# Attention's output stage: residual and bias as matmuls, the norm read from PSUM, and mask work moved between engines

**Trace summary.** One profiled execution on the slowest core, in us unless ns is written; L12 is line 12 of the kernel. 1 busy time (PEld: TensorE's weight loads), 2 busy tenths in 40 slices (PEclk: granted clock), 3 DMA queues, 4 the chain that ended last, 5 costly groups with the idle time before them and its releaser, 6 DMA issues.

```text
span 270.4 us, 4651 instructions; the slowest of 8 cores (267.7 to 270.4 us)
## 1 busy us (share of the span) xinstructions
PE 230.8 (85%) x1678; PEld 175.1 (65%) x1678; DVE 196.6 (73%) x496; ACT 159.4 (59%) x279; POOL 40.3 (15%) x69
## 2 busy tenths in 40 slices
PE   7889998899986977988959989996899988689883
PEld 7644223344533956878839978874788876479873
DVE  1798899989998878999559997301944324399963
ACT  2278796899647544976745866365012133459893
POOL 2500950000010230023210133100000000001211
PEclk9999999999999599999998999999599999999999
DMA  6896342134000000000000000000000000000001
GB/s 124 245 325 199 140 158 78 25 133 158 0 2 1 0 4 0 0 4 0 4 0 0 2 0 1 2 0 0 0 2 0 0 0 1 0 4 0 22 19 39
DMA packets 4758, 11.44 MB, mean 42 GB/s; under 512 B 384, under 2 KB 2432, under 8 KB 4608
## 3 DMA queue, kind: packets, MB, share of 16 engines
q1 hardware_dynamic: 4736, 11.16, 13.7%
HBM read 10.63 MB, written 0.52 MB: 41 GB/s over the span
## 4 chain that ended last, share of the span: by engine, by line
PE 41%; DVE 31%; issue 15%; ACT 10%; POOL 1%; DVEq 0%; POOLq 0%; ACTq 0%
PE psum L673 11%; DVE gat_y L273 9%; DVE att_wt L1132 4%; DVE gat_t L289 4%; ACT att_wt L1030 3%; PE psum L960 3%; PE psum L426 3%; PE psum L537 3%; PE psum L1000 2%; PE psum L983 2%; PE psum L927 2%; PE psum L988 2%; PE psum L520 1%; PE psum L403 1%; PE psum L233 1%
## 5 line engine op out<-in xcount | busy, mean ns | idle before, releaser
L1132 DVE SCALAR_TENSOR_TENSOR att_wt<-att_wt,clip_high 128x1024 f32<-128x1024 f32 x32 | 40.1, 1296 | 2.8 <-ACT att_wt L1030 2.6
L1030 ACT ACTIVATE att_wt<-psum,bounds 128x1024 f32<-128x1024 f32 x32 | 34.0, 1116 | 5.7 <-PE psum L960 5.6
L673 PE MATMUL psum<-fc_H,clip_high 128*128 128x257 f32 x128 | 31.7, 407 | 3.4 <-DVE clip_high L571 3.4
L403 PE MATMUL psum<-ident,gat_pr 128*128 128x128 f32 x192 | 25.8, 277 | 7.8 <-ACT gat_pr L352 7.8
L426 PE MATMUL psum<-gat_H,gat_prT 128*128 128x128 f32 x256 | 31.9, 278 | 0.1
L673 PEld LDWEIGHTS psum<-fc_H,clip_high 128*128 128x128 f32 x128 | 26.0, 206 | 7.9 <-issue 3.7
L136 POOL TENSOR_TENSOR ln_rstd<-ln_var_eps,minus_half 128x1 f32<-128x1 f32 (+2 forms) x21 | 18.6, 887 | 82.6 <-DVE ln_var_eps L123 82.5
L426 PEld LDWEIGHTS psum<-gat_H,gat_prT 128*128 128x128 f32 x256 | 29.9, 192 | 0.7 <-ACT gat_prT L359 0.2
L403 PEld LDWEIGHTS psum<-ident,gat_pr 128*128 128x128 f32 x192 | 20.9, 141 | 11.2 <-ACT gat_pr L352 11.1
L352 ACT ACTIVATE gat_pr<-gat_t,gat_shift 128x1024 f32<-128x1024 f32 x16 | 18.4, 1149 | 15.7 <-DVE gat_shift L293 8.5
L359 ACT ACTIVATE gat_prT<-psum 128x1024 f32<-128x1024 f32 x24 | 24.2, 1007 | 0.0
(11 more groups left out here) (163 smaller groups left out, 413.2 us busy)
## 6 DMA issues: line engine op xcount, KB each, us to landing
adj<-in_adjT SPq DMA_DIRECT2D x8, 512.0 KB, 8.1
adj<-in_adj SPq DMA_DIRECT2D x8, 512.0 KB, 3.3
later<-in_later SPq DMA_DIRECT2D x1, 1420.0 KB, 14.5
x<-in_x SPq DMA_DIRECT2D x2, 256.0 KB, 3.4
out_x<-x SPq DMA_DIRECT2D x4, 128.0 KB, 1.8
first<-in_first SPq DMA_DIRECT2D x1, 257.0 KB, 5.2
```

Source lines behind the costliest of these rows:

```text
L403: last = pe.transpose(self.turned(t)[:, j * P:(j + 1) * P], self.m["pr"][:, t % 3, j * P:(j + 1) * P], self.w["ident"])
L673: last = pe.matmul(self.acc(t), self.prT[:, j, t * P:(t + 1) * P], self.H[:, j, 1:W2 + 2], start=(j == 0), stop=(j == NT - 1))
L1030: act.activation(self.wt[:, u % WT_RING, 2 * p:2 * p + 2, :], self.scores[:, 2 * p:2 * p + 2, :], ACT.Exp, bias=self.w["minus_clip"][:], s ...
L1132: dve.scalar_tensor_tensor(out=wt, in0=wt, scalar=LOWEST_WEIGHT, in1=high, op0=ALU.max, op1=ALU.min).then_inc(self.wt_made, 1)
```

**Timings so far.**

- median of 3 runs: 271.97 us (271.83 to 272.43)
- the profiled execution's own time: 272.24 us
- its span, slowest core (0): 270.4 us (cores 267.7 to 270.4)
- PE busy: 230.8 us, 85%
- DVE busy: 196.6 us, 73%
- ACT busy: 159.4 us, 59%
- POOL busy: 40.3 us, 15%
- chain that ended last, by engine: PE 41%, DVE 31%, issue 15%, ACT 10%

**Task.**

```
def _L0_gnn_ref(x, adj_matrix, Wq, bq, Wk, bk, Wv, bv, Wo, bo, gamma, beta):
    q = (x @ Wq.T + bq).reshape(B, N, H, Dh).transpose(0, 2, 1, 3)    # k, v alike; kc, vc in 8 chunks of 128
    scores = jnp.einsum('bhnd,bhjcd->bhnjc', q, kc) / jnp.sqrt(jnp.asarray(Dh, dtype=q.dtype))
    scores = jnp.clip(scores, -10.0, 10.0)
    scores = jnp.where(mask == 0, jnp.asarray(-10.0, scores.dtype), scores)
    attn = jax.nn.softmax(scores, axis=-1)                            # within a chunk
    ctx = jnp.einsum('bhnjc,bhjcd->bhnd', attn, vc)                   # summed over the chunks
    out = ctx @ Wo.T + bo
    out = out + x
    mu = jnp.mean(out, axis=-1, keepdims=True)
    var = jnp.mean(jnp.square(out - mu), axis=-1, keepdims=True)
    return (out - mu) * jax.lax.rsqrt(var + EPS) * gamma + beta

h = jnp.maximum(_layernorm(x, axis=-1), 0.0)
x = x + _L0_gnn_ref(h, adj, ...)
h = jnp.maximum(_layernorm(x, axis=-1), 0.0)
x = x + _L1_gnn_ref(h, adj, ...)     # and so on for layers 2 and 3
```

**Modification.**

- In the output projection of the second half of the rows, DVE no longer adds `hb`. PE adds the residual (hT against the identity) and the bias (a row of ones against bo) into the same PSUM tile, two more matmuls per row tile, four tiles. The norm reads PSUM.
- The last piece is projected from four sources instead of three, since the DVE addition of unit (3, 1) is dropped. Sources 0 and 1 run before job `O` of the piece ahead of it, 2 and 3 behind.
- `xb` is made by DVE at unit 3, in place of the second half of `hb`, and no longer by POOL.
- The first four `nbias` conversions come at units 12 to 15 instead of 8 to 11.
- Two pairs of `R` jobs of the first group come half a unit later.
- The next norm's y of tiles 4 and 5 is scaled by ACT instead of DVE, behind `gat1`'s first two pairs. Eight warming transposes are added behind the last projection, and those inside `gat1`'s preparation no longer wait for the norm.

```
-NBIAS_AT = 8
+CONSTS = 8
+NBIAS_AT = 12
...
             if g == 0:
                 self.at[u + 1] += [("rows", g, 0)]
-                self.late[u + 1] += [("R", g, 0), ("R", g, 1)]
-                self.at[u + 2] += [("R", g, 2), ("R", g, 3)]
+                self.at[u + 2] += [("R", g, 0), ("R", g, 1)]
+                self.late[u + 2] += [("R", g, 2), ("R", g, 3)]
                 continue
...
-ADDS = [7, 10, 11]
+ADDS = [7, 10]
...
+    def z(self, t):
+
+        if t < HALF_TILES:
+            return self.hb[:, t, :]
+        if t < NT - LAST:
+            return self.res(("O", 1, 0))[:, (t - HALF_TILES) * P:(t - HALF_TILES + 1) * P]
+        return self.scores[:, t - (NT - LAST), 0:F]
...
+    def tensor_residual(self, pe, t):
+
+        pe.matmul(self.z(t), self.hT[:, t * P:(t + 1) * P], self.w["ident"], start=True, stop=False)
+        pe.matmul(self.z(t), self.ones[:], self.w["later"][0:1, LATER["bo"]], start=False, stop=False)
...
             for t in range(width // P):
+                if k > 0:
+                    self.tensor_residual(pe, start // P + t)
                 for s in range(HALF // width):
                     at = s * width + t * P
                     last = pe.matmul(dst[:, t * P:(t + 1) * P], self.total[:, k, at:at + P], w["later"][:, LATER["wo"]],
-                                     start=(s == 0), stop=((s + 1) * width == HALF))
+                                     start=(k == 0 and s == 0), stop=((s + 1) * width == HALF))
...
         if source == 0:
             pe.wait_ge(self.exp_made, 2 * UNITS)
-            pe.wait_ge(self.added, ADDS[2])
-            rows = self.total[:, 0, :]
-        else:
-            self.wait_used(pe, ("R", 4, source - 1))
-            rows = self.part[:, part_number(4, source - 1) % PARTS, :]
+            pe.wait_ge(self.consts_made, CONSTS)
+        self.wait_used(pe, ("R", 3 + source // 2, source % 2))
+        rows = self.total[:, 0, :] if source == 0 else self.part[:, part_number(3 + source // 2, source % 2) % PARTS, :]
         for t in range(LAST):
+            if source == 0:
+                self.tensor_residual(pe, NT - LAST + t)
...
             for j in self.jobs.late[u]:
+                if j == ("O", 1, 0):
+                    for source in range(2):
+                        self.tensor_last_O(pe, source)
                 self.tensor_job(pe, j)
-        for source in range(3):
+        for source in range(2, 4):
             self.tensor_last_O(pe, source)
+        self.wait_used(pe, ("rows", 4, 0))
+        for _ in range(WARM):
+            pe.transpose(self.psum[:, 7, 0:P], self.w["ident"], self.w["ident"])
...
+    def vector_xb(self, dve):
+        beta = self.w["later"][:, LATER["beta"]].rearrange("p (o f) -> p o f", o=1).broadcast_to([P, NT, F])
+        dve.tensor_tensor(self.xb[:], self.x[:], beta, ALU.add).then_inc(self.xb_made, 1)
...
-            if u in (2, 3):
-                self.vector_hb(dve, u - 2)
+            if u == 2:
+                self.vector_hb(dve, 0)
+            if u == 3:
+                self.vector_xb(dve)
...
         job("R", 4, 1)
-        self.vector_add(dve, 3, 1)
         for t in range(HALF_TILES):
             self.vector_x(dve, t)
         next_norm.vector_statistics(dve, 0, HALF_TILES)
-        job("O", 1, 0)
         z_norm.vector_statistics(dve, second[0], second[-1] + 1)
         next_norm.vector_minus_mr(dve, 0, HALF_TILES)
         for t in second:
             self.vector_centre(dve, t)
-        for t in third:
-            dve.wait_ge(self.O_done, t - third[0] + 1)
-            dve.tensor_tensor(self.z[:, t, :], self.scores[:, t - third[0], 0:F], self.hb[:, t, :],
-                              ALU.add).then_inc(self.z_made, 1)
         z_norm.vector_statistics(dve, third[0], NT)
...
-        for t in range(HALF_TILES, NT):
+        next_norm.vector_minus_mr(dve, second[0], second[-1] + 1)
+        for t in third:
             next_norm.vector_scale(dve, t)
...
-        pool.wait_ge(w["later_here"], 16)
-        pool.tensor_tensor(self.xb[:], self.x[:],
-                           w["later"][:, LATER["beta"]].rearrange("p (o f) -> p o f", o=1).broadcast_to([P, NT, F]),
-                           ALU.add).then_inc(self.xb_made, 1)
...
+            for t in range(HALF_TILES, NT - LAST):
+                norm1.scalar_relu_scale(act, t)
             for p in range(2):
                 gat1.scalar_H(act, p)
...
-            pe.wait_ge(norm1.mv_made, NT - 2)
             for _ in range(WARM):
-                pe.transpose(psum[:, 1, 0:P], w["ident"], w["ident"])
+                pe.transpose(psum[:, 7, 0:P], w["ident"], w["ident"])
```

More of the change, by code:

```diff
@@ L162, in wait_y, with __init__, vector_stats @@
             eng.wait_ge(self.y_made, tiles - self.by_act)
+class ZNorm(Norm):
+    def __init__(self, c, tag, att, x, x_ready, ctx):
+        super().__init__(c, tag, x, None, x_ready, ctx)
+        self.att = att
+    def vector_stats(self, dve, t):
+        self.att.wait_z(dve, t)
+        dve.bn_stats(self.stats[:, t, :], self.att.z(t)).then_inc(self.stats_made, 1)
 class Gat:
@@ L809, in __init__ @@
         self.hb = sb("hb", [P, NT, F])
+        self.ones = sb("ones", [1, P])
         self.xb = sb("xb", [P, NT, F])
@@ L821, in __init__ @@
         self.part = sb("part", [P, PARTS, HALF])
-        self.z = self.hb
         self.first_exp = sb("first_exp", [P, 1])
@@ L845, in __init__, with wait_z @@
         self.work_used = [c.sem(f"{tag}_work_used{b}") for b in range(8)]
-        self.z_norm = Norm(c, f"{tag}_z", self.z, None, self.z_made, tmp)
+        self.z_norm = ZNorm(c, f"{tag}_z", self, self.hb, self.z_made, tmp)
     def res(self, job):
         return self.psum[:, self.jobs.bank(job), :]
+    def z(self, t):
[4 more added lines that the diff above has]
+        return self.scores[:, t - (NT - LAST), 0:F]
+    def wait_z(self, eng, t):
+        if t < HALF_TILES:
+            eng.wait_ge(self.z_made, t + 1)
+        elif t < NT - LAST:
+            eng.wait_ge(self.work_full, self.jobs.full(("O", 1, 0)))
+        else:
+            eng.wait_ge(self.O_done, t - (NT - LAST) + 1)
+    def tensor_residual(self, pe, t):
+        pe.matmul(self.z(t), self.hT[:, t * P:(t + 1) * P], self.w["ident"], start=True, stop=False)
+        pe.matmul(self.z(t), self.ones[:], self.w["later"][0:1, LATER["bo"]], start=False, stop=False)
     def wait_used(self, eng, job):
@@ L927, in tensor_last_O @@
                 mm = pe.matmul(self.scores[:, t, 0:F], rows[:, at:at + P], self.w["later"][:, LATER["wo"]],
-                               start=(source == 0 and s == 0), stop=(source == 2 and s == 1))
-            if source == 2:
+                               start=False, stop=(source == 3 and s == 1))
+            if source == 3:
                 mm.then_inc(self.O_done, 1)
@@ L1079, in scalar @@
     def scalar(self, act, next_norm):
-        act.wait_ge(self.consts_made, 7)
+        act.wait_ge(self.consts_made, CONSTS)
         act.activation(self.first_exp[:], self.w["minus1"][:], ACT.Exp)
@@ L1156, in vector_job @@
             self.vector_split(dve, k)
+        elif kind == "O" and k == 1:
+            return
         elif kind == "R":
@@ L1173, in vector_job @@
             dve.wait_ge(self.hb_made, k + 1)
-            dve.tensor_tensor(self.z[:, tiles, :], rows[:, 0:width // P, :], self.hb[:, tiles, :],
+            dve.tensor_tensor(self.hb[:, tiles, :], rows[:, 0:width // P, :], self.hb[:, tiles, :],
                               ALU.add).then_inc(self.z_made, width // P)
@@ L1211, in vector_hb @@
                                  op1=ALU.add).then_inc(self.hb_made, 1)
+    def vector_xb(self, dve):
+        beta = self.w["later"][:, LATER["beta"]].rearrange("p (o f) -> p o f", o=1).broadcast_to([P, NT, F])
+        dve.tensor_tensor(self.xb[:], self.x[:], beta, ALU.add).then_inc(self.xb_made, 1)
     def vector_centre(self, dve, t):
         dve.wait_ge(self.z_norm.mv_made, t + 1)
-        dve.scalar_tensor_tensor(out=self.z[:, t, :], in0=self.z[:, t, :], scalar=self.z_norm.mv[:, t, 0:1],
+        dve.scalar_tensor_tensor(out=self.hb[:, t, :], in0=self.z(t), scalar=self.z_norm.mv[:, t, 0:1],
                                  in1=self.w["later"][:, LATER["gamma"]], op0=ALU.subtract,
                                  op1=ALU.mult).then_inc(self.zg_made, 1)
+        if t == NT - LAST - 1:
+            dve.wait_ge(self.zg_made, t + 1)
+            dve.sem_inc(self.work_used[self.jobs.bank(("O", 1, 0))], 1)
     def vector_x(self, dve, t):
@@ L1222, in vector_x @@
         dve.wait_ge(self.zg_made, t + 1)
-        dve.scalar_tensor_tensor(out=self.x[:, t, :], in0=self.z[:, t, :], scalar=self.z_norm.rstd[:, t:t + 1],
+        dve.scalar_tensor_tensor(out=self.x[:, t, :], in0=self.hb[:, t, :], scalar=self.z_norm.rstd[:, t:t + 1],
                                  in1=self.xb[:, t, :], op0=ALU.mult, op1=ALU.add).then_inc(self.x_out, 1)
@@ L1313, in gpsimd @@
```

(5 more changed lines are left out.)

**Outcome.** Change in run time: -0.39%.

The changed kernel took 270.9 us (median of 7 runs, 270.46 to 271.2) against 271.97 us (7 runs, 271.34 to 272.43): 0.9961 of the time before, 95% interval 0.9949 to 0.9973, 1.07 us faster. The forecast was 271.5 us. Five of the 70 runs of the experiments further down took 284 to 291 us, and the medians given there include them while the ratios leave them out.

A forecast was written before the change was run, and what follows sets the result against it. DVE was taken to bound the attention units, with ACT equally full at units 8 to 11, and a dependent chain the tail; 271.97 − 2.0 (front) + 1.6 (tail) gave about 271.5 us, range 270.0 to 273.1.

The forecast's parts named there:

- Two clips lost 2.2 us beside GpSimd's instruction for x plus beta: Front: two clips took 4.53 us beside POOL's xb, against 2.35 elsewhere; moving xb to DVE nets 1.6 us.
- the 0.6 us of hb: Front: DVE work on hb that the change removes, counted as 0.6 us gained within the net 1.6 us.
- The mask conversions leave the units where ACT was full: Front: conversions move to where ACT was busy 5.76 of 12 us, freeing units 8 to 11; perhaps 0.4 us more.
- the 2.0 us of the sum: Front: total gain claimed ahead of the tail, 1.6 us from xb and hb plus 0.4 us from mask conversions.
- The clock falls to the 1.2 GHz level at the same place: Tail: some 38 of 56 projection records run slow, PE ends 1.85 us later; tail loses about 1.6 us.
- allowed a few tenths: Tail: the added warming transposes and ACT's later y were to cost a few tenths of a us at most.
- The rival: Tail: 1.2 GHz through all 56 records, gat1's first pairs slip, about 273.2 us; slower given 0.32 overall.

**Why the prediction was right in its direction, and what it mis-sized.**

The kernel was forecast 0.5 us faster and became 1.07 us faster. **The main cause is that the attention units end earlier.** From the clips of unit 4 (the VectorE instructions that clip and mask its weights) to the last clips, a core that ran undisturbed took 46.14 us before and 44.78 us after, 1.36 us less. About 0.9 us of it is what was left, at the last clips, of the time that VectorE had lost beside a GpSimd instruction, and 0.50 us comes from moving mask conversions out of a stretch where ScalarE (ACT) was full. Shown by a run: the kernel before with only the changes ahead of the tail made, and the tail left as it was, ran the same 44.78 us and took 270.34 us, 0.9942 of the time before (0.9922 to 0.9962), while the whole change gave 0.9961 (0.9949 to 0.9973). The tail is the stretch from the last clips to the first long instruction of the next layer.

1. *Two clips lost 2.2 us beside GpSimd's instruction for x plus beta; moving it to VectorE and dropping half of hb gains 1.6 us.* The contention was real: the pair took 4.53 us before and 2.34 us after, and the way from unit 4's to unit 5's clips did shrink by 1.66 us (5.49 to 3.83 us). The step that failed is the passing on of that gain to the end, and what was not passed on is the 0.6 us of hb. With x plus beta moved alone, in the kernel before, unit 5's clips ended 1.05 us sooner (4.44 us behind unit 4's) and the last clips 0.92 us sooner. With half of hb dropped as well, and conversions and R jobs (the matmuls that spread the softmax reciprocals, and the products made from them) as before, it was 1.66 us at unit 5 and 0.93 us at the last clips: VectorE waited 0.64 us for ACT two units on. The page "SBUF — State Buffer" of the Trainium skill, section "Who interferes with whom", says that a VectorE instruction with two SBUF inputs contends with a GpSimd instruction that reads SBUF; the clip reads two SBUF operands, and this case's 4.53 against 2.34 us agrees.

2. *The mask conversions leave the units where ACT was full: perhaps 0.4 us.* Right. With the R jobs (see 1) as before the change, the units took 45.21 us with the conversions early and 44.71 us with them late, 0.50 us. ACT was busy 10.00 of 10 us from 50 us on in the first and 7.92 in the second.

3. *The R jobs that moved were given no term.* With x plus beta on VectorE they cost 0.07 us (44.71 against 44.78). With it on GpSimd they saved 0.44 us (45.29 against 44.85). So moving x plus beta and moving the R jobs are alternatives: either brings the units to about 44.8 us once the masks are late, both bring no more. Putting x plus beta back on GpSimd in the changed kernel cost only 0.07 us there (44.85 against 44.78), though the pair of clips beside it again took 4.42 us. This is why the front gave 1.36 us (0.93 + 0.50 − 0.07) and not the 2.0 us of the sum.

4. *The clock falls to the 1.2 GHz level at the same place, 56 matmul records end PE's work 1.85 us later, and the tail loses 1.6 us.* This step failed twice. First, the clock did not fall: the granted clock was 1.00 from 86 to 94 us on every core after the change, where the slowest core had 0.57 before. In the profiles of the kernels with the old tail 22 of 24 cores showed a dip between 86 and 104 us, in those of the five kernels with the whole new tail none of 40. Second, the end of PE's work set the old tail only where the clock was down through the projection, as on core 0. At full clock PE was done 11.9 us behind the last clips, but VectorE reached the last tiles at 13.3 us and began their norm at 13.7 us. The new projection ends at 14.3 us, and the norm begins there, so PE's end came 2.4 us later and the path grew by only 0.67 us. From there on to the next layer's first long instruction both take 8.0 us. The eight transposes behind the projection, allowed a few tenths, cost nothing: without them the tail was the same 22.34 to 22.37 us.

5. *The rival: 1.2 GHz through all records, 273.2 us.* It did not occur in any of 48 cores with the longer projection. Its price lay just above the forecast's own upper bound of 273.1 us. The page "TensorE: Matmul & The Clock Gate" of the Trainium skill, section "What's actually happening", says that the throttled state is the default and that activity releases it. The traces agree in part: PE was busy 2.76 of 4 us from 86 to 90 us on the slowest core before, with 0.57 granted, and 4.00 of 4 us after, with 1.00; but another core before was busy 2.69 of the same 4 us with 1.00 granted. What in the new tail keeps the clock up was not isolated: without the eight transposes seven of eight cores still held it, and the eighth fell to 0.65 from 94 to 98 us.

6. *Behind the tail nothing was expected.* The first graph layer became 0.28 us shorter with the new tail (37.74 against 38.02 us), though its code is unchanged; the reason is open.

The sum, then: 1.36 us won in front, 0.67 us lost in the tail and 0.28 us won in the first graph layer give 0.97 us on a core at full clock. On the four of eight cores that had paid about 1 us for a dip before (22.7 us of tail instead of 21.7) it is about 2.0 us. On the cores whose granted clock was 0.88 from 20 to 34 us only 0.46 us was won in front, and the sum is 0.1 us. The measured 1.07 us is near the first of these, but it is not derived from them: the time is that of whichever core is slowest, and the stretch behind the tail varied by 2.8 us from core to core before and 2.1 us after, with the clock there. How much the absent dips gave was not isolated. That the forecast came within 0.6 us of the measured time is in part luck: it took 0.6 us too much in front and 0.9 us too much loss in the tail (1.6 against 0.67 us at full clock), and the two misses partly cancelled. Its own terms, 271.97 − 2.0 + 1.6, give 271.57 us.

**What to carry to other kernels.**

Time that one engine gets back counts only up to the next engine's pace: read how far behind the others are over the same stretch, and treat two edits that relieve the same engine there as alternatives until both have been tried together. Before a stretch is priced at the clock of the profiled core, read the other cores: on this one the slow clock had made PE the limit, on the rest VectorE was, and added PE work cost less than was priced, with a clock that no longer fell. Splitting the trace at one event that every core shows (here the last clip) resolved differences of 0.1 us that the timed ratios, with intervals of about 0.4%, could not. The pieces have to cover the whole span: here 0.28 us were won, and most of the two profiles' difference arose, in a stretch whose code had not changed.

**What the runs showed of the hardware that was not expected.**

- The place of the dip matters more than its depth. Before, cores with a clock of 0.65 to 0.70 from 86 to 90 us and 0.87 to 0.92 from 90 to 94 us had the same tail as the core without a dip, 21.67 to 21.70 us, since VectorE bound it. With the old tail behind the new front, two cores at 0.57 from 86 to 90 us and 1.00 from 90 us on had 21.72 and 21.73 us, as much as the core without a dip (21.72). Core 0 before, at 0.57 until 94 us, paid 1.06 us. A dip between 94 and 98 us, where PE and ACT hand the next layer's rows to each other, cost 0.9 to 1.2 us, and one of 0.50 that lasted beyond 98 us about 2 us.
- A matmul against a row of ones, with one partition of operands, costs what a full one costs: its two records take 0.48 us in the timeline, beside 0.39 us for the two of a 128-partition residual (ends of matmuls are modelled).
- On 13 of the 72 cores profiled, with old and new tails alike, the granted clock from 20 to 34 us was 0.88 instead of 1.00. Before, this cost 0.74 us by the last clips, counted from the end of unit 3's (51.76 against 51.02 us); after the change it costs 1.64 us (51.30 against 49.66 us), so the two cores that had it were the two slowest: core 7 ended its last clips at 79.77 us where core 3 did at 78.35 us.
